# Routed attention with feed-forward: semaphore waits and their carriers, the copies of the slot codes, and the place of the last output products

**Profiler page.** The page is one execution under the profiler, slowest core; times in us unless marked ns, Lnnn a source line. Parts: engine busy times, 40 slices in busy tenths (PEclk is TensorE's granted clock), DMA queues, the critical chain, the costliest instruction groups (busy, mean ns, idle before and its releaser), DMA issues.

```text
span 2448.1 us, 58963 instructions
## 1 busy us (share of the span) xinstructions
PE 2278.7 (93%) x17506; PEld 1439.6 (59%) x17506; DVE 2009.5 (82%) x5459; ACT 2236.1 (91%) x6757; POOL 1749.9 (71%) x1803
## 2 busy tenths in 40 slices
PE   3899999999999999999999999999999999999997
PEld 2465656665656655666655666656666656566555
DVE  6788888898888898888898888888888988888974
ACT  3899999999999999999999999999999999999995
POOL 3777677777778777777776777776777776787773
PEclk9999999999999999999999999999999999999998
DMA  5223232223222222233222322232322232322220
GB/s 146 68 51 70 65 70 61 66 59 70 66 67 68 61 63 68 63 70 70 55 70 61 70 69 67 56 70 64 70 62 66 58 70 67 71 64 61 62 67 14
DMA packets 85214, 161.06 MB, mean 66 GB/s; under 512 B 21441, under 2 KB 47937, under 8 KB 84897
## 3 DMA queue, kind: packets, MB, share of 16 engines
q1 hardware_dynamic: 84896, 157.30, 27.9%
HBM read 14.61 MB, written 4.19 MB: 8 GB/s over the span
## 4 chain that ended last, share of the span: by engine, by line
PE 53%; ACT 21%; DVE 11%; issue 11%; POOL 2%; DVEq 0%; ACTq 0%; POOLq 0%
PE p_sum L440 12%; PE p_alt L440 9%; PE p_pt L468 7%; PE p_pt L457 6%; PE p_qk L408 3%; PE p_misc L483 3%; ACT hT L703 3%; ACT cs L697 3%; PE p_sum L448 2%; ACT later L710 2%; PE p_qk L409 2%; ACT p_exp L727 2%; POOL scaled L1374 2%; DVE neg_max L1038 2%; ACT p_exp L725 2%
## 5 line engine op out<-in xcount | busy, mean ns | idle before, releaser
L1374 POOL TENSOR_SCALAR scaled<-exp,recip,wslot 128x128 f32<-128x128 f32 (+1 forms) x1024 | 505.5, 503 | 599.0 <-DVE recip L1046 599.0
L1356 POOL TENSOR_TENSOR prod_k<-k_sb,pair_cs 128x1024 f32<-128x1024 f32 x256 | 605.6, 2366 | 18.7 <-ACT k_sb L739 18.4
L1038 DVE TENSOR_REDUCE neg_max<-merged 128x4 f32<-128x1024 f32 (+1 forms) x512 | 473.5, 941 | 2.2
L440 PE MATMUL p_sum<-rot 64*128 64x256 f32 (+1 forms) x2048 | 416.2, 485 | 0.0
L440 PE MATMUL p_alt<-rot 64*128 64x512 f32 (+1 forms) x2048 | 414.5, 483 | 0.0
L1365 POOL TENSOR_TENSOR rot<-prod_q 128x512 f32<-128x512 f32 x256 | 326.1, 1274 | 30.9 <-PE p_sum L448 18.5
L1019 DVE TENSOR_TENSOR prod_q<-p_qk,pair_cs 128x1024 f32<-128x1024 f32 x256 | 311.2, 1216 | 38.5 <-issue 34.9
L1365 POOL TENSOR_TENSOR rot<-prod_k 128x512 f32<-128x512 f32 x256 | 326.1, 1274 | 18.3
L468 PE MATMUL p_pt<-probsT,v_sb 128*64 128x256 f32 (+1 forms) x2048 | 225.7, 342 | 88.8 <-ACT probsT L734 88.8
L457 PE MATMUL p_pt<-cst,probs 128*128 128x128 f32 x1536 | 269.1, 284 | 26.6 <-ACT yT L745 17.7
L734 ACT ACTIVATE probsT<-p_pt 128x384 f32<-128x384 f32 x512 | 246.7, 482 | 46.1 <-PE p_pt L457 45.2
(11 more groups left out here) (155 smaller groups left out, 4992.5 us busy)
## 6 DMA issues: line engine op xcount, KB each, us to landing
pair_cs<-cs SPq DMA_DIRECT2D x1024, 128.0 KB, 2.3
code_pair<-code SPq DMA_DIRECT2D x512, 8.0 KB
x_ln<-in_L_attn_x_dram SPq DMA_DIRECT2D x32, 128.0 KB, 2.3
x_out<-in_L_attn_x_dram SPq DMA_DIRECT2D x32, 128.0 KB, 2.2
out_dram<-x_out SPq DMA_DIRECT2D x32, 128.0 KB, 2.2
wq_sb<-in_L_attn_wq_dram SPq DMA_DIRECT2D x1, 512.0 KB, 3.6
wo_sb<-in_L_attn_wo_dram SPq DMA_DIRECT2D x1, 512.0 KB, 4.5
cst<-shape_constants SPq DMA_DIRECT2D x1, 384.0 KB, 3.9
```

The lines of the kernel that those rows point to most:

```text
L440: mm(to, q, key, start=(factor is code_pair), stop=False)
L1038: nc.vector.tensor_reduce(neg_max[:, m, to], merged[:, m, cols].rearrange("p (a j) -> p a j", a=4), AX.X, ALU.max, negate=True).then_inc(m ...
L1356: tt(prod_k[:, :, :].rearrange("p c (s i) -> p c s i", s=2), k_sb[:, kv % 2].rearrange("p c (o i) -> p c o i", o=1).broadcast_to([128, 2, ...
L1374: ts(scaled[:, r, cols], exp0[:, r, cols], recip0[:, r, n:n + 1], wslot[:, par, n, g, 0:1], ALU.mult, ALU.mult).then_inc(scaled_made, 1)
```

**Timings so far.**

- time, median of 3 runs: 2451.33 us (2451.16 to 2451.7)
- time of the profiled execution: 2449.9 us
- its span: 2448.1 us
- granted TensorE clock, mean: 0.995
- PE busy: 2278.7 us, 93%
- ACT busy: 2236.1 us, 91%
- DVE busy: 2009.5 us, 82%
- POOL busy: 1749.9 us, 71%
- chain that ended last: PE 53%, ACT 21%, DVE 11%, issue 11%, POOL 2%

**Reference program.**

```python
xn = layernorm(x)
q, k, v = xn @ wq, xn @ wk, xn @ wv          # 16 query heads, 4 key/value heads, D = 64
logits = xn @ wr                             # 4 nodes per head; each token joins its top 2
member = one_hot(top_k(logits, 2)).sum() > 0
pos = cumsum(member) - member                # the token's position within a node
for n in range(4):                           # attention within each node
    qr, kr = rope(q, pos[n]), rope(k, pos[n])
    scores = where(causal & member[n] of the key, qr @ kr.T * SCALE, -1e9)
    outs[n] = softmax(scores) @ v
y = sum of the two chosen outs, weighted by softmax of the two logits
out = x + y @ wo + feed_forward(xn)
```

**Modification.**

1. The second copy of the codes goes: ACT writes one copy, scaled by 32768, and the DMA reads it twice, for both sides. A fifth row of `code_pair` holds the constants 32768 and -32768, so that the sum is 32768 squared times (match - 1); POOL sets it in the prologue with four memsets.
2. Three waits that other waits cover are dropped, in `merge`, `invert0` and `scale`.
3. The carriers in `codes` (PE), `combine` (DVE) and `scale` (POOL) are dropped; the waits behind which they stood remain, but for the one in `scale`.
4. The output products of the last sequence are spread between the transposes in `finish`. `p_misc` gathers them in the same order as before.

```diff
-        code = sb("code", [64, 2, 2, 2 * N], bf16)
+        code = sb("code", [64, 2, 2 * N], bf16)
...
# place (SP)
-                    sp.wait_ge(code_made, 2 * b + 2)
+                    sp.wait_ge(code_made, b + 1)
+                both = lambda t: t.rearrange("p (o j) -> p o j", o=1).broadcast_to([ND, 2, 2 * N])
                 for h in range(2):
                     head = 2 * hp + h
-                    sp.dma_start(code_pair[64 * h:64 * h + ND, r], code[ND * head:ND * head + ND, par]).then_inc(code_in[r], 16)
+                    sp.dma_start(code_pair[64 * h:64 * h + ND, r], both(code[ND * head:ND * head + ND, par])).then_inc(code_in[r], 16)
...
# codes (PE)
-                pe.sem_inc(pe_waited, 1)
...
+            def project_last(b, par, lo, hi):
+
+                if lo == 0:
+                    pe.wait_ge(out_read, b)
+                    pe.wait_ge(relu_made, HC * b + HC)
+                if hi > HC:
+                    pe.wait_ge(yT_made, HP * b + hi - HC)
+                for n in range(lo, hi):
+                    features, weights = (hT[:, n, :], w2_out[:, n, :]) if n < HC else (yT[:, par, n - HC, :], wo_sb[:, n - HC, :])
+                    last = mm(p_misc[:, 0:256], weights, features, start=(n == 0), stop=(n == HC + HP - 1))
+                if hi == HC + HP:
+                    last.then_inc(out_mm, 1)
...
# finish (PE)
                 transpose_probs(b - 1, 10, 5)
+                project_last(b - 1, 1 - par, 0, 2)
                 transpose_probs(b - 1, 11, 5)
+                project_last(b - 1, 1 - par, 2, 5)
                 mix_values(b - 1, 5, 1 - par, 12)
                 transpose_probs(b - 1, 12, 6)
+                project_last(b - 1, 1 - par, 5, 7)
                 transpose_probs(b - 1, 13, 6)
+                project_last(b - 1, 1 - par, 7, 9)
                 mix_values(b - 1, 6, 1 - par, 14)
                 transpose_probs(b - 1, 14, 7)
+                project_last(b - 1, 1 - par, 9, 12)
                 transpose_probs(b - 1, 15, 7)
+                project_last(b - 1, 1 - par, 12, 15)
                 mix_values(b - 1, 7, 1 - par, 16)
+                project_last(b - 1, 1 - par, 15, 16)
 
             body(pe, steps, prologue)
             finish(B, 0)
-            for part in range(3):
-                project_out(B - 1, (B - 1) % 2, part, False)
             transpose_out(B - 1)
...
# keep_codes (ACT)
-                fn(code[:, par, 0, :], p_misc[0:64, :], ACT.Copy, scale=-1.0, bias=1.0).then_inc(code_made, 1)
-                fn(code[:, par, 1, :], p_misc[0:64, :], ACT.Copy, scale=-BIG).then_inc(code_made, 1)
+                fn(code[:, par], p_misc[0:64, :], ACT.Copy, scale=CODE).then_inc(code_made, 1)
...
# merge, invert0, combine (DVE)
-                if part == 0:
-                    wait(dve, exp1_made, 2 * (b * HP + hp) - 2)
...
-                wait(dve, scaled_made, 2 * G - 2)
...
-                dve.sem_inc(dve_waited, 1)
...
# scale, prologue (POOL)
-                wait(pool, probs_made, G - 1)
-                pool.sem_inc(pool_waited, 1)
...
                 nc.gpsimd.memset(code_pair[:, :, :, :], 0.0).then_inc(zeroed, 1)
+                for n, (row, side, value) in enumerate(((32, 0, CODE), (96, 0, CODE), (32, 1, -CODE), (96, 1, -CODE))):
+                    pool.wait_ge(zeroed, n + 1)
+                    nc.gpsimd.memset(code_pair[row:row + 1, :, side, :], value).then_inc(zeroed, 1)
+                pool.wait_ge(zeroed, 5)
```

More of the change, by code:

```diff
@@ L16 @@
 BIG = 1.0e9
+CODE = 32768.0
 EPS = 1.0e-5
@@ L186, in routed_attention_block @@
         relu_made = sem("relu_made")
-        pe_waited, dve_waited, pool_waited = sem("pe_waited"), sem("dve_waited"), sem("pool_waited")
         out_mm, outT_made, out_tr, out_read = sem("out_mm"), sem("outT_made"), sem("out_tr"), sem("out_read")
@@ L291, in prologue @@
                 sp.dma_start(x_out[:, 0], x_tok[:, 0:1]).then_inc(x_out_in[0], 16)
-                sp.wait_ge(zeroed, 1)
+                sp.wait_ge(zeroed, 5)
                 replicate(0, 0, 0)
@@ L382, in transpose_positions @@
                 pe.wait_ge(pos_made, nb + 1)
-                pe.wait_ge(code_made, 2 * nb + 2)
+                pe.wait_ge(code_made, nb + 1)
                 for part in range(PARTS):
```

**Estimate beforehand.** The prediction took a loop over several engines to bound the body, with PE busy 93% of the span but only 53% of the chain. 2451.3 - 7 (tail) - 9 (carriers) - 1 (code copy) = 2434 us, range 2424 to 2445 us.

**Effect.** The kernel needs nearly the same time, 0.29% less.

| | before | after |
|---|---|---|
| time, median | 2451.39 us (2449.85 to 2452.04, 9 runs) | 2444.05 us (2443.52 to 2445.74, 9 runs) |
| ratio after / before | | 0.9971, 95% interval 0.9962 to 0.9979 |
| span of the profiled execution | 2448.1 us | 2441.8 us |
| granted TensorE clock, mean | 0.995 | 0.999 |
| ACT busy | 2236.1 us | 2222.7 us |

The changed kernel is 7.3 us faster. The forecast was 2434 us: the direction was right and the time lies inside the range of 2424 to 2445 us, at its edge, but the gain is less than half of the 17 us that the sum had.

The account below looks back on a forecast made before the run.

Parts of the forecast that it names:

- the 17 us that the sum had: Whole kernel: 7 us from the tail, 9 from the carriers and 1 from the code copy, taken off 2451.3 us.
- 9 us for the carriers in the body: Body: about three carriers on DVE and two on POOL per batch, 0.06 us gained at each, 0.3 us per batch.
- The code copy: Body: one of two ACT copies of 0.58 us goes; PE waited only 1.8 us for it, so 1 us gained.
- The tail: Last output products: fifteen of sixteen move from behind the last yT copy into PE's pauses, gaining about 7.0 us.
- the forecast's 8.2: Tail: of 8.70 us of products behind the last yT, only about 0.54 us stays, taking away 8.2 us.
- the 1.05 us forecast: Tail, behind the last transposes: PE waits 0.58 us, three products need 1.6 us, so 1.05 us late.
- 0.1 us was forecast: Tail, ahead of the last transposes: PE waits 1.50 us, three products need 1.6 us, so 0.1 us late.
- The memsets: Prologue: four new POOL memsets lie early, while POOL waits for weights, and cost nothing.
- The way to a slower kernel: Body: issue of half-size copies into code_pair doubles from 0.60 us, delaying scores 19 us in all: 2463 us; slower: chance 0.04.

**Why the prediction had the direction right and the size wrong.**

**The main cause.** The gain lies in the tail: the last sequence's output products no longer stand behind its last copy but in PE's pauses ahead of it. With this move alone the kernel took 2441.8 us, 9.7 us less than before, more than the full change brings (7.3 us). The rest of the change costs about 2 to 3 us, since four memsets at the start hold up DVE: with these memsets moved behind POOL's other work the changed kernel took 2441.4 us instead of 2444.05. In between, the 29 steps of the body take 74.074 us each before and 74.080 after.

**The step that failed: 9 us for the carriers in the body.** The forecast read the chain of waits, found about five carriers (the extra semaphore instructions) per sequence on it, and counted 0.06 us saved for each. The price was even too low at the place that was looked at: the pause ahead of a combine on DVE fell from 0.17 to 0.03 us. But the saving did not reach the end of the step. Without carriers and covered waits, and nothing else changed, a step took 74.075 us and the kernel 2449.9 us, within the noise of before. DVE ran 0.16 us ahead, and PE, which waits once a step for DVE's `merged`, started its scores products 0.17 us earlier; but 1.7 us further on its transposes wait for an ACT copy, `probsT`, which had kept its place behind ACT's exponentials, and there PE lost the same 0.16 us again (a pause of 0.30 us instead of 0.14). The chain of waits showed the way through DVE alone; beside it stood a second, over ACT, that ended later still, by 0.14 us. In the other direction nothing covers: with the carriers on DVE and POOL three times each the step grew by 0.65 us and the kernel by 24 us. A cost can bring nothing when it is taken away and be dear to add to. What moved the step down was less work for ACT in the stretch where PE waits for it: with five activations cut to an eighth of their columns, which leaves out part of the result, a step took 0.51 us less, as much as PE had waited there.

Only at the end did shorter waits show: without the carriers the last step, which prepares no further sequence, took 67.8 us instead of 68.3, and with the products moved as well the distance between the last two copies `outT` was 30.1 us instead of 30.6.

**The code copy: 1 us forecast, nothing found.** The reasoning held. ACT lost 0.48 us of work a step and waited 0.48 us longer for PE right after it (0.71 us against 0.23). The Trainium skill, "Perfetto Trace Analysis", section "Identifying the Most-Contended Engine", advises to find the engine with the highest occupancy (for TensorE by other measures) and to optimise it first. In this case's traces ACT is busy 91% of the span, more than DVE and POOL, yet the copy taken from it gave nothing, while work taken from it in another stretch gave 0.51 us a step: the place decided, not the share.

**The tail: 7.0 us forecast, 8.8 us measured with this part alone.** The products behind the last `yT` went from 8.70 to 0.71 us, 8.0 us, near the forecast's 8.2. The products squeezed in ahead of the last mix delayed it by 0.72 us, less than the 1.05 us forecast, and the three ahead of the last transposes delayed nothing, where 0.1 us was forecast: PE still waits 0.56 us behind them. And a term was missing: in the tail before, PE's granted clock stood at 0.50 (1.2 GHz) from 2424 to 2436 us, after PE had been busy for only 2.58 of 6 us. With the products in those pauses it stayed at 1.00, and the last transposes and the last mix took 0.55 and 0.82 us of the chain instead of 0.92 and 1.57 us. Together these terms give 8.4 of the 8.8 us. The forecast took durations from the slow clock and held them fixed.

**The memsets: forecast as free, in fact about 3 us.** The forecast looked only at whether POOL had time, and POOL did. It did not look at who else is held up: two DVE instructions of four columns took 1.62 and 1.82 us instead of 0.17, each until a memset ended. With the memsets later, both were back at 0.17 us and the first `xn` at 9.9 us instead of 12.7. That the total is not further from the forecast is in part luck: the gain by the clock and the loss by the memsets, neither of which it had, partly cancel.

**The way to a slower kernel did not come.** The forecast feared that the issue of the copies into `code_pair` doubles and delays the scores. An issue now takes 0.69 us instead of 0.60, and a step did not grow.

**What to carry to other kernels.**

Before a saving is counted once per step, follow it to the next waits behind it: if an instruction there also waits for something that the saving does not move, the saving ends there, even where the chain of waits passes through it, and the same place may still be dear to make longer. In a tail where PE waits, independent matmuls in its pauses can pay twice, as here: by leaving the end and by keeping the granted clock up. That POOL is idle does not make a memset free; set it beside what DVE is doing at that time.

**What was unexpected of the hardware.**

- A POOL memset of one partition and 2048 bf16 elements takes 1.80 us (7.37 us for four with their pauses), and 128 partitions of 4096 elements take 3.51 us: between these two the time goes with the elements per partition, not with the partitions. Memsets of fewer elements per partition, or fewer memsets, were not tried.
- Beside such a memset a DVE tensor_scalar waited for its end (1.62 and 1.82 us), a tensor_tensor did not (0.17 us).
- Shorter waits in a tail can be lost to the clock. In the traced execution without the carriers, with the output products at their old place, the first of these products began 0.15 us earlier behind the copy `outT` ahead of it, but PE's granted clock from 2436 to 2442 us was 0.64 instead of 0.77, and the first eight products took 6.49 us instead of 5.23. The last distance between two `outT` grew by 1.1 us.
